# Query weights by GpSimd, repeated rows in one DMA, value weights per batch, and patch products in fp32

### What does this kernel compute?

```python
h = tok(x) ; h = concatenate([h, txt], axis=1)            # (64, 193, 128)
h = h + attn(layernorm(h)) ; h = h + ffn(layernorm(h))
# tok
tokens = (einsum('bpi,hi->bph', patches, W) + b) ; concatenate([cls, tokens]) * pos_embed
# attn: qkv = group_norm(x @ W_qkv), heads of 8 (q), 8 (k), 16 (v)
logits = einsum('bhdi,bhdj->bhij', q, k) + einsum('bhdi,dij->bhij', q, rpe_k) \
       + einsum('bhdi,dij->bhij', k, rpe_q)
attn = softmax(logits)
out = group_norm(einsum('bhij,bhdj->bhdi', attn, v) + einsum('bhij,dij->bhdi', attn, rpe_v))
# ffn, twice, i = 0, 1
w_in = x * top_p[..., i:i+1]
out += einsum('ebtf,efd->btd', gelu(einsum('btd,edf->ebtf', w_in, W1) + b1), W2) + sum(b2)
```

### What does the change do?

- Patch stage: the fp32r split goes. ScalarE and VectorE each copy half of the 28 steps, in two parts, into a repacked tile `xs` of 128 rows with two slots; one fp32 product a step. ScalarE stores the tokens, and the weights are loaded behind the first images.
- `q_bd` is no longer written by 16 DMAs, but by five products of GpSimd (`qs0` to `qs4`), `q_f` broadcast times a mask of the groups.
- The scratch is laid out as (source, d, group, row), and `a_rep` is filled by one DMA, not eight.
- `v_pad` is there for each batch, and `vt1` stands behind `vt0`.

```diff
@@ schedule
-EARLY = "txt mean1 var1 inv1 bc1 proj gmean gvar gaff".split()
+EARLY = "txt mean1 var1 inv1 bc1 proj gmean gvar gaff qs0 qs1 qs2".split()
-    "c c c c am0 c am1 c am2 c am3 vt0 hkeep log0 ...
+    "c qs3 c qs4 c c am0 c am1 c am2 c am3 vt0 vt1 hkeep log0 ...
-    "c pv0 c vt1 rec0 pv1 c rec1 place0 ...
+    "c pv0 c rec0 pv1 c rec1 place0 ...
-    ... top c c bcast w2t xin w2t w2t ot a otr a ocopy hres a"
+    ... top c c bcast w2t xin w2t w2t ot a otr qs0 a ocopy qs1 hres a qs2"
+QS = (0, 5, 10, 15, 20, OCT)
@@ patch_embed
         def _(sp):
-            sp.dma_start(wt, a["w_tok"]).then_inc(w_in, 16)
             load(sp, 0, 0)
-            sp.wait_ge(w_ready, 1)
+            sp.wait_ge(wt_zeroed, 1)
+            sp.dma_start(wt[0:ROWS, :, :], a["w_tok"]).then_inc(w_in, 16)
             load(sp, 1, 1)
             with sp.Fori(0, NT0 // 2 - 1) as k:
                 for slot in range(2):
-                    sp.wait_ge(lo_ready, k * (2 * PARTS0) + (slot + 1) * PARTS0)
+                    sp.wait_ge(act_packed, k * 4 + 2 * slot + 2)
+                    sp.wait_ge(dve_packed, k * 4 + 2 * slot + 2)
                     load(sp, k * 2 + 2 + slot, slot)
@@ tensor
-                    for q in range(PARTS0):
-                        pe.wait_ge(lo_ready, ...)
-                        for s in range(q * QS, (q + 1) * QS):
-                            mm(o, wt_hi[:, s, :], xh[:, s, :], start=(s == 0), stop=False)
-                            mm(o, wt_hi[:, s, :], xl[:, s, :], start=False, stop=False)
-                            m = mm(o, wt_lo[:, s, :], xh[:, s, :], start=False, stop=(s == PATCH - 1))
-                        m.then_inc(part_used, 1)
+                    for s in range(PATCH):
+                        if s % QS0 == 0:
+                            half, part = divmod(s // QS0, 2)
+                            pe.wait_ge((act_packed, dve_packed)[half], k * 4 + 2 * slot + part + 1)
+                        m = nc.tensor.matmul(ps[slot][:, 0:n], wt[:, s, :], xs[:, slot, s, :], start=(s == 0), stop=(s == PATCH - 1))
+                    m.then_inc(x_used, 1)
@@ scalar
+            def pack(k, slot):
+                act.wait_ge(x_used, k * 2 + slot + 1)
+                act.wait_ge(x_in[slot], k * X_ALL + X_ALL)
+                for s in (0, QS0):
+                    nc.scalar.activation(xs[0:ROWS, slot, s:s + QS0, :], steps(slot, s, s + QS0), ACT.Copy).then_inc(act_packed, 1)
@@ vector
-                        v.tensor_tensor(xl[0:ROWS, w, :], part_of(slot, q), xh[0:ROWS, w, :].bitcast(F32), ALU.subtract).then_inc(lo_ready, 1)
+                    for s in (HALF, HALF + QS0):
+                        nc.vector.tensor_copy(xs[0:ROWS, slot, s:s + QS0, :], steps(slot, s, s + QS0)).then_inc(dve_packed, 1)
@@ fused_block, sync
                 for src, x in enumerate((k_f, q_f)):
-                    sp.dma_start(u_scratch[:, src, :, :], x[:, :]).then_inc(S["u_out"], 16)
-                for bh in range(BH):
-                    rows = slice(DK * bh, DK * bh + DK)
-                    sp.dma_start(q_bd[rows, :, bh, :], q_f[rows, :].rearrange("p (o r) -> p o r", r=8)).then_inc(S["q_spread"], 16)
+                    sp.dma_start(u_scratch[src, :, :, :].rearrange("d b i -> b d i"), x[:, :]).then_inc(S["u_out"], 16)
                 sp.wait_ge(S["u_out"], t * 32 + 32)
-                for r in range(8):
-                    sp.dma_start(a_rep[r:P - 7 + r:8, :, :], u_scratch[:, :, :, :].rearrange("b s d i -> (s d) b i")).then_inc(S["a_spread"], 16)
+                sp.dma_start(a_rep[:, :, :], u_scratch[:, :, :, :].rearrange("s d b i -> (s d) (b i)").unsqueeze(1)
+                             .broadcast_to([2 * DK, 8, BH * LP])).then_inc(S["a_spread"], 16)
@@ scalar
             def copy_v(b, t):
                 act.wait_ge(S["vt"], t * 2 + b + 1)
-                if b == 1:
-                    act.wait_ge(S["pv_done"], t * 2 + 1)
+                if not is_first(t):
+                    act.wait_ge(S["pv_done"], t * 2 - 1 + b)
@@ gpsimd
+                elif s[:2] == "qs":
+                    o0, o1 = QS[int(s[2]):int(s[2]) + 2]
+                    if s == "qs0":
+                        pool.wait_ge(S["norm"], t * 4 + 2)
+                        if not is_first(t):
+                            pool.wait_ge(S["log_ready"], t * FILLS)
+                    g.tensor_tensor(q_bd[:, o0:o1, :, :],
+                                    q_f[:, 8 * o0:8 * o1].rearrange("p (o r) -> p o r", r=8).unsqueeze(2).broadcast_to([P, o1 - o0, BH, 8]),
+                                    K["mask_bh"].unsqueeze(1).unsqueeze(3).broadcast_to([P, o1 - o0, BH, 8]), ALU.mult).then_inc(S["q_spread"], 1)
```

More of the change, by code:

```diff
@@ L67 @@
 NT0 = B // NB0
-PARTS0 = 4
+QS0 = PATCH // 4
 CO = {}
 _at = 0
-for _n, _w in (("ident", P), ("ones", P), ("g8", P), ("g4", P), ("mask_r", 8), ("mask_q", 8), ("place", HD + HD + HD)):
+for _n, _w in (("ident", P), ("ones", P), ("g8", P), ("g4", P), ("mask_bh", BH), ("mask_r", 8), ("mask_q", 8), ("place", HD + HD + HD)):
     CO[_n] = (_at, _w)
@@ L96 @@
 FILLS = (OCT + 1) // 2
-N_QS, N_AS = 16 * BH, 16 * 8
+QS = (0, 5, 10, 15, 20, OCT)
 LOGS = 4
@@ L132, in patch_embed @@
         n = NB0 * NPATCH
-        wt_hi, wt_lo = sb("wt_hi", [P, PATCH, P], F32R), sb("wt_lo", [P, PATCH, P], F32R)
-        xt = sb("xt", [ROWS, 2, NB0 * NP_ * IMG])
-        xh, xl = sb("xh", [P, PATCH, n], F32R), sb("xl", [P, PATCH, n], F32R)
+        wt = sb("wt", [P, PATCH, P])
+        xt = sb("xt", [ROWS, 2, n * PATCH])
+        xs = sb("xs", [P, 2, PATCH, n])
         tok = sb("tok", [P, 2, n])
-        wt = xt[:, 1, 0:PATCH * P].rearrange("p (s h) -> p s h", h=P)
         ps = [ctx.enter_context(nc.psum_tensor(f"tok_ps{i}", [P, 512], F32)) for i in range(2)]
-        zeroed, w_in, w_hi_ready, w_ready = sem("zeroed"), sem("w_in"), sem("w_hi_ready"), sem("w_ready")
-        tok_copied, hi_ready, lo_ready, part_used = (
-            sem(n_) for n_ in "tok_copied hi_ready lo_ready part_used".split())
+        zeroed, wt_zeroed, w_in, x_used, tok_copied, act_packed, dve_packed = (
+            sem(n_) for n_ in "zeroed wt_zeroed w_in x_used tok_copied act_packed dve_packed".split())
         x_in = [sem(f"x_in{i}") for i in range(2)]
@@ L145, in patch_embed @@
         block = ctx.enter_context(nc.Block())
-        QS = PATCH // PARTS0
+        HALF = PATCH // 2
+        X_ALL = 16 * C_IN * NB0
         def load(sp, i, slot):
@@ L153, in load, with steps @@
                     sp.dma_start(dst.rearrange("r (y w) -> r y w", w=IMG), src).then_inc(x_in[slot], 16)
[L155 to L162, removed]
+        def steps(slot, s0, s1):
+            return xt[:, slot, :].rearrange("p (n s) -> p s n", s=PATCH)[:, s0:s1, :]
         @block.sync
         def _(sp):
-            sp.dma_start(wt, a["w_tok"]).then_inc(w_in, 16)
             load(sp, 0, 0)
-            sp.wait_ge(w_ready, 1)
+            sp.wait_ge(wt_zeroed, 1)
+            sp.dma_start(wt[0:ROWS, :, :], a["w_tok"]).then_inc(w_in, 16)
             load(sp, 1, 1)
@@ L171, in _ @@
                 for slot in range(2):
-                    sp.wait_ge(lo_ready, k * (2 * PARTS0) + (slot + 1) * PARTS0)
+                    sp.wait_ge(act_packed, k * 4 + 2 * slot + 2)
+                    sp.wait_ge(dve_packed, k * 4 + 2 * slot + 2)
                     load(sp, k * 2 + 2 + slot, slot)
[L175 to L179, removed]
         @block.gpsimd
         def _(pool):
-            for x in (wt_hi, wt_lo):
-                nc.gpsimd.memset(x[64:P, :, :].bitcast(F32), 0.0).then_inc(zeroed, 1)
+            nc.gpsimd.memset(wt[64:P, :, :], 0.0).then_inc(wt_zeroed, 1)
+            nc.gpsimd.memset(xs[64:P, 1, :, :], 0.0).then_inc(zeroed, 1)
         @block.tensor
         def _(pe):
-            mm = nc.tensor.matmul
-            pe.wait_ge(w_ready, 1)
+            pe.wait_ge(w_in, 16)
             with pe.Fori(0, NT0 // 2) as k:
@@ L194, in _ @@
                     pe.wait_ge(tok_copied, k * 2 + slot + 1)
-                    for q in range(PARTS0):
-                        pe.wait_ge(lo_ready, k * (2 * PARTS0) + slot * PARTS0 + q + 1)
-                        for s in range(q * QS, (q + 1) * QS):
-                            o = ps[slot][:, 0:n]
-                            mm(o, wt_hi[:, s, :], xh[:, s, :], start=(s == 0), stop=False)
-                            mm(o, wt_hi[:, s, :], xl[:, s, :], start=False, stop=False)
-                            m = mm(o, wt_lo[:, s, :], xh[:, s, :], start=False, stop=(s == PATCH - 1))
-                        m.then_inc(part_used, 1)
+                    for s in range(PATCH):
[4 more added lines that the diff above has]
+                    m.then_inc(x_used, 1)
         @block.scalar
@@ L216, in _ @@
                 act.dma_start(R["rw"][r:P - 7 + r:8, :], a["rel_rev"][:, c0:c0 + RW]).then_inc(R["const_in"], 16)
-            act.wait_ge(w_in, 16)
-            act.wait_ge(zeroed, 4)
```

(59 more changed lines are left out.)

### Where does the old version spend its time?

One profiled execution on the slowest core, in us unless ns is written; L12 is line 12 of the kernel. 1 busy time (PEld: TensorE's weight loads), 2 busy tenths in 40 slices (PEclk: granted clock), 3 DMA queues, 4 the chain that ended last, 5 costly groups with the idle time before them and its releaser, 6 DMA issues.

```text
span 3889.4 us, 66829 instructions
## 1 busy us (share of the span) xinstructions
PE 3295.7 (85%) x22496; PEld 2686.9 (69%) x22496; DVE 2164.7 (56%) x4181; ACT 1953.9 (50%) x3603; POOL 1197.8 (31%) x1191
## 2 busy tenths in 40 slices
PE   4775788988888888988888889888888889888888
PEld 4664666777677666777776667776776667777776
DVE  6883455555555555555555555555555555555554
ACT  6882344544445544544455444444455445444455
POOL 0000133332333333333233333323333333323335
PEclk9997799999999999999999999999999999999999
DMA  8771111001111111001111111011111110011110
GB/s 187 153 144 49 23 25 24 12 16 22 24 22 24 24 24 24 7 19 24 24 22 24 24 24 20 9 22 24 22 24 24 24 24 9 19 22 24 22 22 5
DMA packets 263695, 124.72 MB, mean 32 GB/s; under 512 B 118494, under 2 KB 262174, under 8 KB 263326
## 3 DMA queue, kind: packets, MB, share of 16 engines
q1 hardware_dynamic: 261250, 118.87, 15.6%
q10 hardware_dynamic: 2416, 5.47, 0.4%
HBM read 106.03 MB, written 14.97 MB: 31 GB/s over the span
## 4 chain that ended last, share of the span: by engine, by line
issue 56%; POOL 21%; PE 10%; DVE 2%; SPq 1%; ACT 1%; POOLq 1%; DMA 0%; ACTq 0%; DVEq 0%
POOL gelu L914 20%; PE bank L432 3%; PE bank L508 1%; PE bank L473 1%; PE bank L461 1%; POOL gst L927 1%; PE bank L467 1%; SPq L392 1%; PE bank L441 1%; ACT gelu L842 1%; POOLq L913 0%; PE bank L445 0%; PE bank L442 0%; DVE gelu L623 0%; PE bank L531 0%
## 5 line engine op out<-in xcount | busy, mean ns | idle before, releaser
L914 POOL TENSOR_TENSOR gelu<-gelu 128x386 f32<-128x386 f32 x1024 | 1041.1, 1025 | 2105.8 <-ACT gelu L842 2102.2
L841 ACT ACTIVATE gelu<-bank,b_s 128x386 f32<-128x386 f32 x1024 | 595.4, 581 | 1080.9 <-DVE gelu L623 1068.5
L432 PE MATMUL bank<-gelu,w_s 128*128 128x386 f32 x2048 | 855.3, 504 | 33.6 <-POOL gelu L914 30.1
L623 DVE TENSOR_TENSOR gelu<-bank,ratio 128x386 f32<-128x386 f32 x1024 | 562.9, 555 | 475.5 <-PE bank L445 469.9
L441 PE MATMUL bank<-x_hi,w_hi 128*128 128x386 f32 x1024 | 542.9, 530 | 265.9 <-ACT gelu L841 264.6
L842 ACT ACTIVATE gelu<-gelu,b_s 128x386 f32<-128x386 f32 x1024 | 623.8, 609 | 0.0
L441 PEld LDWEIGHTS bank<-x_hi,w_hi 128*128 128x128 f32 x1024 | 196.5, 192 | 441.8 <-ACT gelu L841 353.4
L531 PE MATMUL bank<-k_f,q_bd 128*128 128x193 f32 x1600 | 405.2, 336 | 58.3 <-DVE a_bd L721 58.3
L432 PEld LDWEIGHTS bank<-gelu,w_s 128*128 128x128 f32 x2048 | 374.4, 194 | 82.3 <-POOL gelu L914 57.4
L881 ACT ACTIVATE lp<-bank,mx 128x193 f32<-128x193 f32 x800 | 292.2, 419 | 253.3 <-DVE mx L731 253.3
L731 DVE TENSOR_REDUCE mx<-bank 128x2 f32<-128x386 f32 (+1 forms) x416 | 226.4, 544 | 339.0 <-PE bank L532 336.0
(11 more groups left out here) (145 smaller groups left out, 4942.3 us busy)
## 6 DMA issues: line engine op xcount, KB each, us to landing
a_rep<-u_scratch SPq DMA_DIRECT2D x256, 200.0 KB, 4.7
xt<-in_x SPq DMA_DIRECT2D x192, 196.0 KB
q_bd<-q_f SPq DMA_DIRECT2D x512, 6.2 KB
txt_s<-in_txt SPq DMA_DIRECT2D x32, 128.0 KB, 2.1
u_scratch<-k_f SPq DMA_DIRECT2D x32, 100.0 KB, 2.2
u_scratch<-q_f SPq DMA_DIRECT2D x32, 100.0 KB, 2.2
out<-o_s SPq DMA_DIRECT2D x64, 48.5 KB
out<-o_s SPq DMA_DIRECT2D x64, 48.0 KB
```

The lines of the kernel that those rows point to most:

```text
L432: mm(yb[:, 0:T2], w2_s[:, f, :], gelu1[:, f % RING, :], start=(f == 0), stop=(f == NF - 1)).then_inc(S["w2_done"], 1)
L623: v.tensor_tensor(gelu2[:, f % RING, :], zb[f % 2][:, 0:T2], ratio[:, :], ALU.mult).then_inc(S["z2_done"], 1)
L841: a(gelu1[:, f % RING, :], zb[f % 2][:, 0:T2], ACT.Gelu, bias=b1_s[:, f:f + 1]).then_inc(S["g_done"], 1)
L914: g.tensor_tensor(gelu1[:, f % RING, :], gelu1[:, f % RING, :], gelu2[:, f % RING, :], ALU.add).then_inc(S["hs_done"], 1)
```

### How long did it take before?

| | |
|---|---|
| time, median of 3 | 3904.54 us (3902.61 to 3911.96) |
| profiled execution, its own time | 3891.26 us |
| its span | 3889.4 us |
| busy: PE, DVE, ACT, POOL | 85%, 56%, 50%, 31% |
| patch stage | until about 310 us |
| one pair in the steady loop | 1999.5 to 2110.8: 111.3 us, granted clock 0.95 |
| DMA from 100 to 200 us | 16 engines 77% busy, 154 GB/s |

### Faster or slower?

Run time went down by 7.3%.

The changed kernel takes 3619.84 us (median of 4, 3618.13 to 3624.01), against 3903.57 us for the kernel before in the same comparison: a ratio of 0.9275, 95% interval 0.9253 to 0.9297. It is 284 us faster. Its profiled execution has a span of 3616.3 us, and TensorE's mean granted clock rose from 0.952 to 0.987.

What follows compares the result with a forecast made beforehand. It took ScalarE with the image loads to bound the patch stage, and a stop of every engine once a pair the steady loop. 3904 - 70 - 209 - 10 = 3615 us, given as 3620 us, range 3540 to 3730.

Steps and rivals of the forecast that it cites:

- Main cause: Steady loop: a_rep's loads are issued behind 11.89 us of q_bd issues; VectorE's 6.75 us wait goes, 31 times: 209 us.
- One load: Steady loop: one 1,600 KB DMA for a_rep needs 13 us at most and lands about when VectorE asks.
- The slower side that was feared: Steady loop: one DMA at the pace of one of eight takes 38 us; about 4390 us in all; chance of slower 0.04.
- GpSimd's products: Steady loop: 3,200 more GpSimd columns, 8.5 us a pair, partly ahead of ring-freeing sums; with slower VectorE, 2.5 us back.
- The forecast's other way: Steady loop: GpSimd's added columns slow VectorE's SBUF work, within the 2.5 us a pair given back.
- Value weights: Steady loop: early transpose of batch 1's values gives 1 us a pair; TensorE waited 1.3 us before its products.
- TensorE's clock: Steady loop: the clock, which fell after the stall (products twice as long), should give about 1.5 us a pair.
- Patch stage: Patch stage, 277 us before: 16 tiles at 13 us, 208 us, so 70 us are saved.
- the loop's forecast: Loop: 209 us from 31 stalls and 10 us from the first pair; clock, values and GpSimd together net nothing.

### Why was the prediction right?

The forecast was 3620 us, range 3540 to 3730; the time is 3619.84 us. The agreement to a microsecond is partly luck, since steps missed in both directions. The main cause of the gain is the order of SyncE's queue: with the 16 query-weight DMAs merely moved behind the loads of a_rep, the kernel before became 258 us faster.

**Main cause: right, and shown.** The forecast said that VectorE's 6.75 us stall at the masks of a_rep, once a pair, came from the loads standing behind 11.89 us of query-weight issues in SyncE's queue, and that the whole machine stood still for it. With those 16 DMAs put behind the loads, and nothing else changed, the kernel before took 3653.27 us where it had taken 3911.67. With them put back ahead of the one load, the changed kernel took 3800.9 us and waited 6.05 us a pair again. The usual pair lost 7.1 us by the order alone, a little more than the wait itself, which was 6.9 us on average after the first pair. That everything stood still shows in 4 us inside one stall of the kernel before (us, then busy of PE, PEld, DVE, ACT, POOL, granted clock, DMA share, GB/s):

```profile
1878.96:1882.96 4.00, 0.00 (x0) 0.00 (x0) 0.11 (x1) 0.00 (x0) 0.00 (x0) 0.83 0.78 134
```

**One load: priced too high, and not part of the cause.** The single 1,600 KB load was bounded at 13 us from a slower, crowded load; it landed in 9.8 us. Eight loads, issued over 5.15 us with the last landing about 4.7 us later, take as long: with eight loads in the changed kernel the time was 3615.72 us. The slower side that was feared, 38 us for one DMA at the pace of an eighth of it, did not occur.

**GpSimd's products: the price right, its parts wrong.** The forecast said 8.5 us of work a pair and 2.5 us of delay. A product of 640 columns took 1.29 us (median), and the five of a steady pair 6.8 us together, since the estimate scaled the 386-column sum by its columns. The delay is still 2.4 to 3.0 us a pair: with the query weights on DMAs behind the load the usual pair is 100.8 us, where it is 103.2 to 103.8 with the products, and the kernel 3555.16 us. It comes at least in part through the ring of four gelu tiles: TensorE waited 97.6 us for GpSimd's sums against 45.5 us there. That the sums themselves became longer (1025 to 1103 ns) is not the products' doing: they took 1101 ns in that kernel without products, and 1022 ns where DMAs ahead of the load brought the stall back.

The forecast's other way, that GpSimd slows VectorE's SBUF work, adds 0.3 us a pair in the masks: the three masks of 768 columns took 1383 ns on average, against 1283 in the kernel with the DMAs behind the load. That GpSimd can slow VectorE shows best on small operations, and in both kernels alike, so it is no part of the products' price. In the timeline of the changed kernel, products of the group affine follow one another, alone in the first pair and beside three of GpSimd's sums in a steady one:

```profile
257.87 0.16 DVE L648 TENSOR_TENSOR gst<-vec,gst 128x4 f32<-128x4 f32 x1 [1.12 <-POOL gst L906]
258.07 0.16 DVE L650 TENSOR_TENSOR gst<-gst 128x4 f32<-128x4 f32 x1
...
1793.16 2.93 POOL L893 TENSOR_TENSOR gelu<-gelu 128x386 f32<-128x386 f32 x3
1793.32 0.92 DVE L650 TENSOR_TENSOR gst<-gst 128x4 f32<-128x4 f32 x1
1794.27 0.92 DVE L652 TENSOR_TENSOR gst<-vec,gst 128x4 f32<-128x4 f32 x1
```

The same operation in a steady pair of the kernel before:

```profile
1856.11 0.92 DVE L671 TENSOR_TENSOR gst<-gst 128x4 f32<-128x4 f32 x1
```

Four columns from SBUF take 0.16 us alone and 0.92 us beside the sums. The Trainium skill, page "SBUF — State Buffer", section "SBUF: two separate sides", says that VectorE operations with two SBUF inputs and GpSimd share a port pair under an exclusive lock, so that one blocks while the other runs; the trace agrees, with 0.92 us beside sums of about 1.0 us.

**Value weights: right.** 1 us a pair was forecast. Undone, they cost 24 us in all, 0.8 us a pair.

**TensorE's clock: this step failed.** The forecast said that the clock, low after the stall, would give back 1.5 us a pair. It was read from one pair, that of 1999.5 us in the kernel before, whose first logit products ran at half the clock. That was an exception: of the 31 pair lengths of the kernel before, 6 are 111.7 to 112.2 us, the others mostly 109.2 to 109.9. In the long ones the logits lasted 19.0 to 19.2 us, in the usual ones 16.6, as they do after the change (16.5). In a usual pair the low clock fell on MLP products ahead of the logits, while VectorE was busy without a gap. These are two stretches of 2 us of a usual pair of the kernel before, the second when the logits begin (columns: PE, PEld, DVE, ACT, POOL, granted clock, DMA share, GB/s):

```profile
2547.11:2549.11 2.00, 2.00 (x5) 1.66 (x6) 2.00 (x3) 1.50 (x3) 1.18 (x2) 0.50 0.07 21
2551.11:2553.11 2.00, 1.86 (x11) 1.89 (x12) 0.28 (x1) 1.94 (x4) 1.00 (x1) 1.00 0.00 0
```

So the mean clock rose from 0.952 to 0.987 and the usual pair gained nothing from it. The mean pair stood 0.6 us above the usual one before, and 0.5 us after. The price itself is real where the low clock lasts into the logits: about 2.5 us in those long pairs, and about 1.7 us in each of ten pairs of the changed kernel with its query weights by DMA ahead of the load (logits of 17.8 to 18.4 us). Other executions of the kernel before took longer at a lower mean clock (3917.71 us at 0.944, 3902.3 at 0.950, against 3891.26 at 0.952 in the profiled one), so in the medians the clock may give some 10 us that these two traces don't show.

**Patch stage: right.** 70 us were forecast; the first scratch store came 71.5 us earlier, and with the new patch stage alone the kernel was 69 us faster. A tile was forecast at 12.2 us on TensorE and 12.3 us of loads at 195 GB/s, and taken as 13 in the sum; TensorE took 12.04 us, and the loads moved 213 GB/s in the changed kernel's execution.

Together: the loop's forecast, 219 us, was 17 us too much by the spans (175.4 + 22.2 + 4.0 = 201.6 us). The missing clock gain, about 46 us over 31 pairs, was partly made up by a stall worth 7.1 us and not 6.75 and by the first pairs. The parts, each measured by a run of its own, come to nearly the whole: 258 us for the order, 69 for the patch stage and 24 for the value weights, less 65 for the GpSimd products, are 286 us, against 284.

### What carries over to other kernels?

Read the issues of a DMA queue as a list of work in order: the load that an engine will ask for first is issued first. Here one edit of order was worth 258 us by itself, where the whole change was worth 284. Where a wait of one load stops everything, ask what stands ahead of it in its queue before anything is moved to another engine; the move to GpSimd, as made here, cost 65 us against the mere reordering (3619.84 and 3555.16 us). A price read from one pair of a loop should be checked against the lengths of the other pairs, and a slow operation found after a change against the same operation before it.

### What did the runs show of the hardware?

- One DMA of 1,600 KB that repeats 16 rows on eight partitions each landed in 9.8 us, as soon as eight DMAs of 200 KB issued one after another (5.15 us of issue and 4.7 us from the last one to its landing).
- Sixteen DMAs of 6.2 KB took 11.7 to 11.9 us to issue on SyncE's queue, and 16.1 us when issued right behind the 1,600 KB load.
- GpSimd's product of 640 columns with both operands broadcast took 1.29 us, its sum of 386 plain columns 1.01 us: 2.0 and 2.6 ns a column.
- A fp32 product stream without gaps kept the clock at 1.00 from 100 to 200 us, at 12.04 us a tile; the fp32r stream with waits in it had 0.91.
- The same loads ran at 213 GB/s in one kernel's profiled execution and at 197 in another's, both with the DMA engines at least 98% busy. Why stays open.
